# Ninth harmonic of two neighbouring tiles in one 512-column matmul with block-diagonal weights

### Which function is being tuned?

```python
def tensor_product(x_e, sh, w, C):
    acc = sh[:, 0:1] * (x_e @ C[:, 0, :])
    for s in range(1, S):
        acc = acc + sh[:, s:s + 1] * (x_e @ C[:, s, :])
    return acc * w
```

### What does the change do?

The fifth slice, half empty, goes. The ninth harmonic of tiles 0 and 2 goes to the lower half of a slice of 256 edges, that of tiles 1 and 3 to its upper half. One matmul of this slice against cpair (lower rows: the ninth weights, then zeros; upper rows: zeros, then the ninth weights; 512 columns) opens the sums of two tiles, and four products per tile follow. VectorE makes z in three instructions instead of one. Each group's harmonics come in four transfers instead of two. The code of the set-up (loads and zeroing of cpair, the count of loads) is left out here.

```diff
@@ -1801,12 +1806,15 @@
                     if lag(i, k, 0):
                         g = i * UG + k
                         cols = bass.ds(g * GT * W, GT * W)
-                        wait(sp, e3_z, g - 1)
-                        sp.dma_start(shb[0:D, k % 2], A["ea9"][0:NS:2, cols].partition_broadcast(D)).then_inc(e3_e[k % 2], 16)
+                        wait(sp, e3_z, (g - 1) * 3)
+                        sp.dma_start(shb[0:D, k % 2, 0:NZ - 1], A["ea9"][0:NS - 1:2, cols].partition_broadcast(D)).then_inc(e3_e[k % 2], 16)
                         sp.dma_start(shb[D:128, k % 2, 0:NZ - 1], A["ea9"][1:NS:2, cols].partition_broadcast(D)).then_inc(e3_e[k % 2], 16)
+                        last_row = A["ea9"][NS - 1:NS, cols].rearrange("r (b a e) -> r b a e", b=2, a=2)
+                        for half in range(2):
+                            sp.dma_start(shb[half * D:half * D + D, k % 2, NZ - 1, 0:2 * W].rearrange("p (b e) -> p b e", b=2),
+                                         last_row[:, :, half, :].partition_broadcast(D)).then_inc(e3_e[k % 2], 16)
                     if lag(i, k, 2):
                         weights_load(*lag(i, k, 2))
-                sp.wait_ge(e3_pad, 1)
                 each_step(sp, body)
 
             @block.scalar
@@ -1871,7 +1879,7 @@
                 def transposes(i, k):
                     g = i * UG + k
                     pe.wait_ge(e3_g[k], i * 64 + 64)
-                    wait(pe, e3_z, g)
+                    wait(pe, e3_z, g * 3)
                     for t in range(GT):
                         last = pe.transpose(bank[0][:, t * 128:(t + 1) * 128], ga[:, (k % GR) * GT + t, :], ident[:])
                     last.then_inc(e3_X, 1)
@@ -1879,11 +1887,14 @@
                 def products(i, k, t):
                     g = i * UG + k
                     if t == 0:
-                        pe.wait_ge(e3_z, g + 1)
+                        pe.wait_ge(e3_z, g * 3 + 3)
                         wait(pe, e3_ev, (g - 1) * 2)
-                    for j in range(NZ):
+                    if t % 2 == 0:
+                        pe.matmul(kv_of(k)[:, t:t + 2, :], z[:, k % 2, NZ - 1, t // 2 * W:(t // 2 + 1) * W], cpair[:],
+                                  start=True, stop=False)
+                    for j in range(NZ - 1):
                         last = pe.matmul(kv_of(k)[:, t, :], z[:, k % 2, j, t * 128:(t + 1) * 128], ckv[:, j, :],
-                                         start=(j == 0), stop=(j == NZ - 1))
+                                         start=False, stop=(j == NZ - 2 and t % 2 == 1))
                     if t == GT - 1:
                         last.then_inc(e3_V, 1)
 
@@ -1918,7 +1929,6 @@
 
             @block.vector
             def _(dve):
-                dve.memset(shb[D:128, :, NZ - 1, :], 0.0).then_inc(e3_pad, 1)
                 dve.memset(D3[:], 0.0).then_inc(e3_i, 1)
                 dve.memset(crow[:], -BIG).then_inc(e3_i, 1)
                 dve.memset(ones_c[:], 1.0).then_inc(e3_i, 1)
@@ -1927,10 +1937,15 @@
                 def harmonics(i, k):
                     g = i * UG + k
                     dve.wait_ge(e3_X, g + 1)
-                    dve.wait_ge(e3_e[k % 2], i * (UG // 2 * 32) + (k // 2 + 1) * 32)
+                    dve.wait_ge(e3_e[k % 2], i * (UG // 2 * 64) + (k // 2 + 1) * 64)
                     wait(dve, e3_V, g - 1)
-                    dve.tensor_tensor(z[:, k % 2], bank[0][:].unsqueeze(1).to_broadcast([128, NZ, GT * W]), shb[:, k % 2],
-                                      ALU.mult).then_inc(e3_z, 1)
+                    x_pairs = bank[0].rearrange("p (b a e) -> p b a e", b=2, a=2)
+                    for half in range(2):
+                        rows = slice(half * D, half * D + D)
+                        pairs = lambda v: v[rows, k % 2, NZ - 1, 0:2 * W].rearrange("p (b e) -> p b e", b=2)
+                        dve.tensor_tensor(pairs(z), x_pairs[rows, :, half, :], pairs(shb), ALU.mult).then_inc(e3_z, 1)
+                    dve.tensor_tensor(z[:, k % 2, 0:NZ - 1], bank[0][:].unsqueeze(1).to_broadcast([128, NZ - 1, GT * W]),
+                                      shb[:, k % 2, 0:NZ - 1], ALU.mult).then_inc(e3_z, 1)
 
                 def keys_and_values(i, k):
                     g = i * UG + k
```

More of the change, by code:

```diff
@@ L1635, in build @@
         wq = sb("wq", [D, F])
-        ckv = sb("ckv", [128, NZ, 2 * F])
+        ckv = sb("ckv", [128, NZ - 1, 2 * F])
+        cpair = sb("cpair", [128, 2, 2 * F])
         w_out = sb("w_out", [F, D])
@@ L1645, in build @@
             ("l", "p", "dve", "var", "std", "t", "tc", "q", "qc", "o", "x")]
-        NL3 = 9
+        NL3 = 13
         XC = tmp("n3_XC", [PN, NJ, D])
@@ L1660, in _ @@
                 for m, w in ((ckv[:, :, 0:F], "Cqk"), (ckv[:, :, F:2 * F], "Cv")):
-                    L(m[0:D, :, :], A["L3_gnn_" + w][:, 0:NS:2, :])
-                    L(m[D:128, 0:NZ - 1, :], A["L3_gnn_" + w][:, 1:NS:2, :])
+                    L(m[0:D, :, :], A["L3_gnn_" + w][:, 0:NS - 1:2, :])
+                    L(m[D:128, :, :], A["L3_gnn_" + w][:, 1:NS:2, :])
+                for half in range(2):
+                    L(cpair[half * D:half * D + D, half, 0:F], A["L3_gnn_Cqk"][:, NS - 1, :])
+                    L(cpair[half * D:half * D + D, half, F:2 * F], A["L3_gnn_Cv"][:, NS - 1, :])
                 sp.wait_ge(n3_x, 1)
@@ L1685, in _ @@
                 pool.wait_ge(n3_p, n)
-                pool.memset(ckv[D:128, NZ - 1, :], 0.0).then_inc(n3_p, 1)
-                pool.wait_ge(n3_p, 5)
+                pool.memset(cpair[0:D, 1, :], 0.0).then_inc(n3_p, 1)
+                pool.memset(cpair[D:128, 0, :], 0.0).then_inc(n3_p, 1)
+                pool.wait_ge(n3_p, 6)
                 pool.wait_ge(n3_dve, 8)
@@ L1695, in _ @@
                 c.link(dve.tensor_scalar(dst_i[:], dst_i[:], 0, None, ALU.max))
-                dve.wait_ge(n3_p, 5)
+                dve.wait_ge(n3_p, 6)
             @block.scalar
@@ L1727, in build @@
         e3_n = [sem(f"e3_n{k}") for k in range(2)]
-        (e3_one, e3_oa, e3_X, e3_z, e3_wq, e3_V, e3_ev, e3_s, e3_S, e3_acc, e3_M, e3_Mx, e3_i, e3_pad) = [
+        (e3_one, e3_oa, e3_X, e3_z, e3_wq, e3_V, e3_ev, e3_s, e3_S, e3_acc, e3_M, e3_Mx, e3_i) = [
             sem("e3_" + x) for x in
-            ("one", "oa", "X", "z", "wq", "V", "ev", "s", "S", "acc", "M", "Mx", "i", "pad")]
+            ("one", "oa", "X", "z", "wq", "V", "ev", "s", "S", "acc", "M", "Mx", "i")]
         S3 = softmax_sems("b3", bank[7])
```

### What does the profiler show before the change?

One profiled execution on the slowest core, in us unless ns is written; L12 is line 12 of the kernel. 1 busy time (PEld: TensorE's weight loads), 2 busy tenths in 40 slices (PEclk: granted clock), 3 DMA queues, 4 the chain that ended last, 5 costly groups with the idle time before them and its releaser, 6 DMA issues. The chain is left out here.

```text
span 3251.4 us, 51407 instructions
## 1 busy us (share of the span) xinstructions
PE 2501.8 (77%) x14056; PEld 2148.3 (66%) x14056; DVE 2233.4 (69%) x4902; ACT 858.8 (26%) x2404; POOL 2066.4 (64%) x2122
## 2 busy tenths in 40 slices
PE   3777778516666666477777773999999999999986
PEld 3777777515565555455555562888888888888872
DVE  4555555537778777645556533688888888888886
ACT  1111111125655564111111101122223323322231
POOL 2777777367777770067777743777776766676710
PEclk7777777557777877689999975999999999999985
DMA  2434434133333330044555533998888888899930
GB/s 70 94 87 86 85 86 87 22 70 55 59 52 52 57 58 9 4 134 152 163 153 161 155 99 98 230 210 215 209 209 208 207 206 205 205 210 207 211 86 10
DMA packets 332848, 404.36 MB, mean 124 GB/s; under 512 B 171101, under 2 KB 202721, under 8 KB 332410
## 3 DMA queue, kind: packets, MB, share of 16 engines
q1 hardware_dynamic: 251124, 251.20, 33.7%
q0 software_dynamic: 66560, 96.41, 14.2%
q10 hardware_dynamic: 14976, 54.53, 4.9%
HBM read 339.81 MB, written 62.07 MB: 124 GB/s over the span
## 5 line engine op out<-in xcount | busy, mean ns | idle before, releaser
L1885 PE MATMUL psum<-ckv,z 128*128 128x256 f32 x4160 | 965.3, 382 | 0.0
L1885 PEld LDWEIGHTS psum<-ckv,z 128*128 128x128 f32 x4160 | 764.7, 191 | 97.2
L985 POOL DMA_INDIRECT ga<-T,src_i x416 | 434.1, 1043 | 150.8 <-issue 125.9
L1778 POOL DMA_INDIRECT acc<-QW,dst_i x416 | 397.2, 955 | 183.2 <-issue 110.6
L1786 POOL DMA_INDIRECT ga<-XX,src_i x416 | 397.4, 955 | 153.3 <-issue 121.6
L280 POOL DMA_INDIRECT ga<-TA,src_i x416 | 410.9, 988 | 126.7 <-issue 126.7
L280 POOL DMA_INDIRECT ga<-T,src_i x416 | 396.0, 952 | 149.2 <-issue 123.7
L1932 DVE TENSOR_TENSOR z<-psum,shb 128x2560 f32<-128x2560 f32 x104 | 293.3, 2820 | 55.0 <-PE psum L1876 55.0
L462 PE MATMUL psum<-wre,re 128*128 128x68 f32 x832 | 214.8, 351 | 134.9 <-DVE oneT L336 84.6
L1079 PE MATMUL psum<-HT,wy 128*128 128x128 f32 x1664 | 282.1, 339 | 5.9 <-DVE wy L1321 4.8
L462 PEld LDWEIGHTS psum<-wre,re 128*128 128x128 f32 x832 | 173.6, 259 | 156.6 <-issue 149.3
(11 more groups left out here) (337 smaller groups left out, 4082.4 us busy)
## 6 DMA issues: line engine op xcount, KB each, us to landing
shb<-in_ea SPq DMA_DIRECT2D x104, 640.0 KB
WKV<-wkvo ACTq DMA_DIRECT2D x104, 512.0 KB
shb<-in_ea SPq DMA_DIRECT2D x104, 512.0 KB
wkv<-WKV SPq DMA_DIRECT2D x104, 512.0 KB
dl<-DL SPq DMA_DIRECT2D x208, 128.0 KB
win<-TB SPq DMA_DIRECT2D x416, 32.0 KB
ga<-T,src_i POOLq DMA_INDIRECT x832
ef<-in_ea SPq DMA_DIRECT2D x104, 128.0 KB
```

The lines of the kernel that those rows point to most:

```text
L985: pool.indirect_dma_start(ga[:, ring(g) + t, :], None, T1, bass.IndirectOffsetOnAxis(ap=src_i[:, g * GT + t:g * GT + t + 1], axis=0)).then ...
L1778: pool.indirect_dma_start(qg[:, (g % QR) * GT + t, :], None, QW, bass.IndirectOffsetOnAxis(ap=dst_i[:, g * GT + t:g * GT + t + 1], axis=0) ...
L1885: last = pe.matmul(kv_of(k)[:, t, :], z[:, k % 2, j, t * 128:(t + 1) * 128], ckv[:, j, :], start=(j == 0), stop=(j == NZ - 1))
```

### How fast was the old version?

| | |
|---|---|
| time, median of three runs | 3249.71 us |
| profiled execution, time | 3253.11 us |
| its span | 3251.4 us |
| TensorE busy over the span | 2501.8 us (77%) |
| VectorE busy | 2233.4 us (69%) |
| GpSimd busy | 2066.4 us (64%) |
| ScalarE busy | 858.8 us (26%) |
| product matmuls of the fourth edge stage, busy | 965.3 us in 4160 instructions |
| multiply that makes z, busy | 293.3 us in 104 instructions |

### Did it help?

New time over old: 1.0051, so slower.

The changed kernel takes 3267.21 us (median of 9 runs, 3260.26 to 3274.26) against 3249.77 us for the kernel before on the same chip: ratio 1.0051, 95% interval 1.0036 to 1.0066, 17 us slower.

What follows compares the result with a forecast made beforehand. TensorE was taken to bound the fourth edge stage (busy 398.04 of 400 us). 3249.7 + 10 for VectorE's unabsorbed work + about 2 for badly placed slack - 1 for the memset = 3261 us, between 3245 and 3285.

Steps and rivals of the forecast that it cites:

- TensorE brings nothing: Fourth edge stage's products: same columns, 8.6 us per group before and after; at most 1 us of issue over 104 groups.
- the way to the other side: Steps without softmax absorb VectorE's work, 416 saved weight loads give 20 ns each: 3241 us; faster by over 0.2%: 0.08.
- The transfers cost nothing: Harmonics' DMA: the same bytes in two more transfers per group, which nothing waits for.
- The microsecond for the memset that goes: Ahead of the first load, a memset is dropped: 1 us less.
- VectorE gets heavier: Making z: 3.13 us against 2.82 per group, plus 23 us and some 7 us of gaps over 800 us.
- The slack: VectorE's waits for TensorE, 23 us in 800, absorb part of 30 us added; 7 us remains, 10 over the stage.
- slack in the wrong place: Allowance in the fourth edge stage for VectorE waits that lie badly for the added work: about 2 us.

Runs made afterwards that it cites:

- TensorE's part alone: Kernel before with one 512-column product opening two tiles and four 256-column products per tile, VectorE's multiply and transfers unchanged: 3246.63 us, ratio 0.9994.

### Why was the prediction right, and where it wasn't?

The main cause of the measured 17 us is VectorE's time for z, and most of it one thing: the second half-height multiply is on partitions 64 to 127, and the full-height one behind it starts at partition 0 again. With both small multiplies kept on partitions 0 to 63 and all else of the change in place, the kernel took 3248.0 us, as long as before (ratio 0.9992, 0.9983 to 1.0001), and the stage 1101.1 us instead of 1117.9. The other way round, with only VectorE's multiply split in three and all else as before, the kernel took 3258.6 us with both small multiplies on partitions 0 to 63 (ratio 1.0031) and 3271.4 with the second on 64 to 127 (1.0063). With the move, TensorE, which bounds the stage, waits longer for what VectorE makes: per period of four groups, after which the stage's work repeats, 0.38 us more for the message tile (the values times the softmax weights, which TensorE's sums read), 0.24 more for the maxima and 0.08 more for the scores.

TensorE brings nothing: right. Four products of 256 columns were forecast to cost what two of 512 do. The 512-column instructions start 0.43 us apart, those of 256 columns 0.216. With TensorE's part alone the kernel took 3246.6 us, ratio 0.9994 (0.998 to 1.0008). So the way to the other side that the prediction named, weight loads of the products that prove not quite hidden, was not taken. Nor does the product itself bring anything: two kernels with the same work on VectorE and the sums equally late, one with the 512-column products and one without, took 3248.0 and 3248.5 us.

The transfers cost nothing: right. Four transfers per group instead of two, alone, gave 0.9999 (0.9985 to 1.0013), and the DMA's busy share over 2200 to 2600 us was 0.87 in the change, below the 0.89 of before. The microsecond for the memset that goes can't be told: it lasted 0.91 us, and the first transpose of the stage starts anywhere between 2018.4 and 2024.1 us in the profiles of the ten kernels.

VectorE gets heavier: right, and in size nearly so by luck. Forecast were 0.31 us of work and 0.1 us of gaps per group. Measured from start to start, the making of z went from 2.73 to 3.11 us, 0.37 more. But the step mis-sized its parts. The small multiplies were priced at their length, 0.42 us each. With both on partitions 0 to 63, the next instruction starts 0.335 and 0.331 us behind their starts and 2.198 behind that of the large one, 2.86 in all, only 0.13 more than before; what nearly filled the forecast is the move between halves, 0.24 us, which the prediction didn't have. Each instruction that begins in the other half starts 31 ns behind the end of the one in front; without a move it starts 74 or 75 ns ahead of that end. The Trainium skill has a model for this in VectorE: DVE Perf Modes, section "Two Vector instructions with no wait between them": an instruction starts only when every earlier Vector instruction has finished if one of its inputs starts in another quadrant (a group of 32 partitions) than the first input of the last instruction that read the same memory, or its output in another than the last output into the same memory. The trace agrees: two of the three instructions start behind that end, at about 105 ns each. That is 0.21 of the 0.24 us; the rest is that the second small multiply lasts 428 ns instead of 405 and that the next instruction starts 2208 ns behind the start of the large one instead of 2198, and no run shows why. For the multiplies without a move, the Trainium skill gives, for streams of 32-bit integers, 1.0417 ns per column and about 75 ns per instruction (Vector Engine (DVE) Microarchitecture Reference, section "Measured stream behaviour on trn2"). An estimate from that page is 342 ns for 256 columns and 2208 for 2048; the traces have 335 and 2198.

The slack was mis-sized: this is the step that missed. Slack is the time that VectorE waits for TensorE anyway and that added work can fill. The prediction set 23 us of such waits against 30 us of added work in 800 us and let 7 through, 10 over the stage, with 2 us more for slack in the wrong place. The case that it reckoned, VectorE's added work with products, sums and transfers as before, was run: the kernel took 3271.4 us, and its stage 18.3 us more instead of 12. A period of four groups got 4 times 0.37, 1.49 us, of work on VectorE and became 0.86 longer, so 0.64 was absorbed, where 23 us over the 18.5 periods of 800 us would be 1.24. The waits show which part was slack. Of the 23 us, VectorE's 13.4 at the additions went, and the 9.4 ahead of z stayed (9.1): z waits for its own group's transposes, which TensorE does later when TensorE has itself waited; that this is the reason is argued, not shown.

The added work comes out where TensorE needs a result of VectorE: in that kernel, per period, 0.78 us at the message tile in the step behind the two with softmax (0.48 before) and 0.53 at the maxima in the second softmax step (none before).

One effect was left out, and it went the other way. The pair product ahead of its two tiles moves the sums of an older group 0.43 us later in every step. The change with the sums put back to their old place took 3274.8 us, ratio 1.0069 against 1.0051: the late sums give back 0.34 us per period, some 8 us of stage (1125.7 to 1117.9). TensorE waits 0.41 us per period less for VectorE's message tile and 0.34 less for the maxima, and 0.37 more for the scores, because VectorE's additions, and with them the copies ahead of the scores' transposes, end later. The first explanation tried, that late sums cost time, had the opposite sign and fell with that run.

So the range and the direction held, on the right engine. That the forecast of 3261 us was short by only 6 is in part luck: too much slack was granted, the small multiplies were priced too high, and the move between halves and the relief by the late sums weren't seen. What stays open: with the sums early, the period is 44.20 us with the 512-column products and 44.09 without, and no run tells why (the times, 3274.8 and 3271.4 us, can't be told apart by their intervals). And no run adds 0.24 us to VectorE in another way than by the move.

### What carries over to other kernels?

Where one engine is 99% busy and a second 88%, the second's waits are an upper bound of its slack, and not all of it can be used: here 0.64 of 1.24 us per period. Look for each place where the busy engine needs a result of the other, and how late it comes there: the added time may show in a step that has none of the extra load, as here in the one behind the softmax. Splitting a full-height VectorE instruction into half-height ones trades one for three and, if they lie in different halves, pays for each move as well: here 0.24 us per group made the difference between no change and 0.5%. And a reordering within the busy engine shifts when it asks the others for their results; moving such a consumer by one product, without changing any work, was worth 8 to 10 us here while VectorE had added work. Without added work the late order, with the 512-column products, had a period only 0.12 us shorter, some 3 us over the stage, which the times can't tell from zero.

### What did the runs show of the hardware?

- A VectorE multiply of 64x256 from PSUM lasts 405 to 409 ns, and its successor starts 331 to 335 ns behind its start when both are on the same partitions. It starts 441 ns behind it when the successor starts at partition 64, and from partition 64 back to 0 it was 459 ns. The recorded lengths, 409 and 428 ns there, show little of this; the starts do.
- A full-height multiply of 256 elements occupies VectorE for 341 ns, a half-height one for 335 (start to next start, no move): two halves cost nearly twice one full height.
- TensorE's time for 32-bit products went strictly by columns, in two instructions per product: 0.43 us each for 512, 0.216 each for 256, at a granted clock of 1.00. With fewer and longer ones the time of the kernel stayed the same (ratio 0.9994), so no weight load showed.
